# Windowed attention: another order of the subtraction, the query tiles and the preparation, and key strips loaded straight into the tile that is read

## The edit

GpSimd subtracts the maximum of unit t + 2 in step t, not of unit t + 3. The four query copies of a group are spread over two steps: at odd t head 0 (ScalarE) and head 2 (GpSimd) of group (t + 5)/2, at even t head 1 and head 3 of group t/2 + 2. The key strips are read by DMA straight into `kT`, which drops `set_keys` and the two `k_strips` tiles; this load waits for the scores of the group that held the tile three groups ago. A sequence is prepared from step 6 of the sequence two ahead of it (before: from step 0 of the one ahead), and the DMA queue's order follows.

```diff
-        q_set, q_set2, k_set = S.count("a_queries_set", NG), S.count("a_queries_set_pool", NG), S.count("a_keys_set", NG)
+        q_set, q_set2 = S.count("a_queries_set", NG, (0, 1)), S.count("a_queries_set_pool", NG, (2, 3))
...
             if n >= 2:
-                eng.wait_ge(q_set.sem, q_set.at(n - 2))
-                eng.wait_ge(q_set2.sem, q_set2.at(n - 2))
-                eng.wait_ge(k_set.sem, k_set.at(n - 2))
-            eng.dma_start(k_strips[n % 2][:], k_rows[s, heads].rearrange("r c d t -> (r c d) t")).then_inc(strip_in[n % 2].sem, 16)
+                eng.wait_ge(q_set.sem, q_set.at(n - 2, 1))
+                eng.wait_ge(q_set2.sem, q_set2.at(n - 2, 3))
+            if n >= RQ:
+                eng.wait_ge(sc_done.sem, sc_done.at(2 * (2 * (n - RQ) + 1) + 1))
+            eng.dma_start(kT[n % RQ][:, PAD:PAD + SEQ].bitcast(F32), k_rows[s, heads].rearrange("r c d t -> (r c d) t")).then_inc(strip_in[n % 2].sem, 16)
...
-                x = copy(dst, src)
-            x.then_inc(q_set.sem if 0 in heads else q_set2.sem)
-
-        def set_keys(eng, n):
-            ...
-            eng.tensor_copy(kT[n % RQ][:, PAD:PAD + SEQ], k_strips[n % 2][:]).then_inc(k_set.sem)
+                copy(dst, src).then_inc(q_set.sem if r < 2 else q_set2.sem)
...
         def sync(eng):
...
-            for s in range(NSEQ):
-                ...
+            for t in range(NU + 2):
+                s, k = t // GU, t % GU
+                more = s + 1 < NSEQ
+                if k == (0 if s >= 1 else 1) and more:
                     store_queries(eng, s + 1)
                     store_keys(eng, s + 1)
                     strips(eng, s + 1, 0)
+                if t >= 2:
+                    store_out(eng, t - 2)
+                if k == 2 and more:
                     store_values(eng, s + 1)
                     load_values(eng, s + 1)
+                if k in (3, 5, 6) and more:
+                    strips(eng, s + 1, {3: 1, 5: 2, 6: 3}[k])
+                if k == 2 and s >= 1:
+                    load_out(eng, s - 1)
...
+        def set_by_pool(eng, n, r, u):
+            eng.wait_ge(sub_done.sem, sub_done.at(u))
+            set_queries(eng, eng.tensor_copy, n, (r,))
+            eng.wait_ge(q_set2.sem, q_set2.at(n, r))
...
             for t in range(NU):
                 s, k = t // GU, t % GU
-                if t + AHEAD < NU:
-                    less_max(eng, t + AHEAD)
-                if t % 2 == 0 and t + 4 < 2 * NG:
-                    eng.wait_ge(sub_done.sem, sub_done.at(t + AHEAD))
-                    set_queries(eng, eng.tensor_copy, t // 2 + 2, (2, 3))
-                    eng.wait_ge(q_set2.sem, q_set2.at(t // 2 + 2))
-                if k == GU - 3 and s + 2 < NSEQ:
+                if t + 2 < NU:
+                    less_max(eng, t + 2)
+                if t == 0:
+                    set_by_pool(eng, 2, 2, 2)
+                n, r = ((t + 5) // 2, 2) if t % 2 else (t // 2 + 2, 3)
+                if n < NG:
+                    set_by_pool(eng, n, r, t + 2)
+                if k == 4 and s + 2 < NSEQ:
                     norm_root(eng, s + 2)
...
-        PLACES = ((("T",), (), ()), (("q",), (), ("k",)), ((), (), ()), (("v",), (), ()), ((), (), ()), (("op",), (), ()), ((), (), ()), ((), (), ()))
+        def prepared(t, place):
+            names = {(0, 0): "T", (1, 0): "q", (1, 2): "k", (2, 0): "v"} if t < 3 else {(6, 0): "T", (7, 0): "q", (7, 2): "k", (1, 0): "v"}
+            s = t // GU + (2 if t % GU >= 6 else 1)
+            name = names.get((t % GU, place))
+            return ((name, s),) if name and s < NSEQ else ()
...
         def scores(eng, u, c):
...
-                eng.wait_ge(q_set.sem, q_set.at(n))
-                eng.wait_ge(q_set2.sem, q_set2.at(n))
-                eng.wait_ge(k_set.sem, k_set.at(n))
+                eng.wait_ge(q_set.sem, q_set.at(n, 1))
+                eng.wait_ge(q_set2.sem, q_set2.at(n, 3))
+                eng.wait_ge(strip_in[n % 2].sem, strip_in[n % 2].at(n // 2, "q"))
...
         def act(eng):
...
-                if t % 2 == 0 and t + 4 < 2 * NG:
-                    set_queries(eng, eng.copy, t // 2 + 2, (0, 1))
+                n, r = ((t + 5) // 2, 0) if t % 2 else (t // 2 + 2, 1)
+                if n < NG:
+                    set_queries(eng, eng.copy, n, (r,))
...
         def dve(eng):
...
-                if t % 2 == 0 and t + 4 < 2 * NG:
-                    set_keys(eng, t // 2 + 2)
```

More of the change, by code:

```diff
@@ L1303, in attention @@
         with ExitStack() as ahead:
-            q_strips, k_strips = ([ahead.enter_context(nc.sbuf_tensor(f"{name}{p}_a", [P, SEQ], F32)) for p in range(2)] for name in ("q_strips", "k_strips"))
+            q_strips = [ahead.enter_context(nc.sbuf_tensor(f"q_strips{p}_a", [P, SEQ], F32)) for p in range(2)]
             tiles = [[ahead.enter_context(nc.sbuf_tensor(f"{name}{r}_a", [P, *shape], F32R)) for name, shape in (("qd", (NB, HG, QB)), ("kT", (PADDED,)))]
@@ L1307, in attention @@
         qd, kT = [t[0] for t in tiles], [t[1] for t in tiles]
-        yield dict(load_weights=load_weights, store_queries=store_queries, store_keys=store_keys, store_values=store_values, strips=strips, set_queries=set_queries, set_keys=set_keys, bias_out=bias_out, clear_group=clear_group, norm_next=norm_next, root_next=root_next,
+        yield dict(load_weights=load_weights, store_queries=store_queries, store_keys=store_keys, store_values=store_values, strips=strips, set_queries=set_queries, bias_out=bias_out, clear_group=clear_group, norm_next=norm_next, root_next=root_next,
                    set_ones=set_ones, set_masks=set_masks, biases_pe=biases_pe, biases_dve=biases_dve,
@@ L1317, in sb @@
             return main.enter_context(nc.sbuf_tensor(name + "_a", shape, dt))
-        sb("groups", [P, 4 * SEQ + RQ * (HG * SEQ + PADDED)])
+        sb("groups", [P, 2 * SEQ + RQ * (HG * SEQ + PADDED)])
         vb = two("vb", [KW, NB + 1, D])
@@ L1354, in sync @@
             strips(eng, 0, 3)
-            for s in range(NSEQ):
[L1356 to L1359, removed]
+            for t in range(NU + 2):
+                s, k = t // GU, t % GU
+                more = s + 1 < NSEQ
+                if k == (0 if s >= 1 else 1) and more:
                     store_queries(eng, s + 1)
-                if s >= 1:
-                    store_out(eng, u - 1)
-                if more:
                     store_keys(eng, s + 1)
[L1365 to L1368, removed]
                     strips(eng, s + 1, 0)
-                    strips(eng, s + 1, 1)
-                store_out(eng, u + 1)
-                if more:
+                if t >= 2:
+                    store_out(eng, t - 2)
+                if k == 2 and more:
                     store_values(eng, s + 1)
                     load_values(eng, s + 1)
[L1375 to L1384, removed]
+                if k in (3, 5, 6) and more:
+                    strips(eng, s + 1, {3: 1, 5: 2, 6: 3}[k])
+                if k == 2 and s >= 1:
+                    load_out(eng, s - 1)
             load_out(eng, NSEQ - 1)
@@ L1394, in pool @@
             set_queries(eng, eng.tensor_copy, 1, (2, 3))
-            eng.wait_ge(q_set2.sem, q_set2.at(1))
+            eng.wait_ge(q_set2.sem, q_set2.at(1, 3))
             for p in range(2):
@@ L1402, in pool @@
             clear_group(eng, 2)
-            for u in range(1, AHEAD):
-                less_max(eng, u)
+            less_max(eng, 1)
             for t in range(NU):
                 s, k = t // GU, t % GU
-                if t + AHEAD < NU:
-                    less_max(eng, t + AHEAD)
-                if t % 2 == 0 and t + 4 < 2 * NG:
-                    eng.wait_ge(sub_done.sem, sub_done.at(t + AHEAD))
-                    set_queries(eng, eng.tensor_copy, t // 2 + 2, (2, 3))
-                    eng.wait_ge(q_set2.sem, q_set2.at(t // 2 + 2))
-                if k == GU - 3 and s + 2 < NSEQ:
+                if t + 2 < NU:
[6 more added lines that the diff above has]
+                if k == 4 and s + 2 < NSEQ:
                     norm_root(eng, s + 2)
@@ L1416, in pool, with projected @@
                     norms.root(eng, s - 1)
-                if k == 1 and s + 1 < NSEQ:
+                if k == 0 and s >= 1 and s + 1 < NSEQ:
                     bias_out(eng, s + 1)
-        PLACES = ((("T",), (), ()), (("q",), (), ("k",)), ((), (), ()), (("v",), (), ()), ((), (), ()), (("op",), (), ()), ((), (), ()), ((), (), ()))
+                if t == 1:
+                    bias_out(eng, 1)
+        def prepared(t, place):
[3 more added lines that the diff above has]
+            return ((name, s),) if name and s < NSEQ else ()
+        def projected(t):
+            s = t // GU - 1
+            return (s,) if t % GU == 5 and 0 <= s < NSEQ - 1 else ()
         def project_pe(eng, s):
@@ L1540, in pe @@
                         weigh(eng, t - 1, 1)
[L1541 to L1545, removed]
+                    for name, seq in prepared(t, place):
```

(29 more changed lines are left out.)

## The computation

```python
def _L1_attn_ref(x, Wqkv, bqkv, Wout, bout):
    H, WIN = 16, 64                                   # d = 8 features per head
    ...
    qkv = (x @ Wqkv.T + bqkv).reshape(B, S, 3, H, d).transpose(2, 0, 3, 1, 4)
    ...
    scores = jnp.einsum('bhncd,bhnld->bhncl', qc, kb) / np.sqrt(d).astype(np.float32)
    band = (j >= c) & (j < c + WIN)
    scores = jnp.where(band, scores, -jnp.inf)
    attn = jax.nn.softmax(scores, axis=-1)
    o = jnp.einsum('bhncl,bhnld->bhncd', attn, vb).reshape(B, H, S, d)
    ...
    return o @ Wout.T + bout

x = x + _L1_attn_ref(_layernorm(x, axis=-1), ...)
```

## Baseline

| | |
|---|---|
| median of 3 executions | 1940.8 us (1937.64 to 1947.4) |
| the profiled execution's own time | 1944.51 us |
| its span in the profile | 1942.8 us |
| granted TensorE clock, mean over the span | 0.928 |
| TensorE busy, share of the span | 87% |
| VectorE, ScalarE, GpSimd busy | 67%, 55%, 62% |
| attention's score matmuls (L1451), first to last start | 1333.4 to 1701.2 us |

### One profiled run, no edit

How to read it: one execution, slowest core, us unless ns; L and a number is a source line. 1 busy time by engine, 2 the same in 40 slices (tenths; PEclk the granted TensorE clock), 3 DMA queues, 4 the chain that set the end, 5 groups by cost and what they waited for, 6 DMA issues and landing times. The chain is left out here.

```text
span 1942.8 us, 40247 instructions
## 1 busy us (share of the span) xinstructions
PE 1692.8 (87%) x14217; PEld 1452.9 (75%) x14217; DVE 1292.6 (67%) x2980; ACT 1076.6 (55%) x1947; POOL 1200.5 (62%) x1189
## 2 busy tenths in 40 slices
PE   7998998999999899886879999997777776789999
PEld 6887776778878778765668878886666666778887
DVE  2358988888888878889874374435555656546443
ACT  3476767667676576666645543434555555453442
POOL 4248786878878678798967164655444444325664
PEclk9999999999999899998899999997677778789999
DMA  5023333223323233222315011124444444301113
GB/s 145 1 85 103 117 97 102 92 89 115 102 97 112 78 117 97 94 90 80 98 39 147 6 50 38 47 74 147 113 121 123 112 117 134 85 24 43 45 49 103
DMA packets 141088, 171.22 MB, mean 88 GB/s; under 512 B 32246, under 2 KB 76316, under 8 KB 140892
## 3 DMA queue, kind: packets, MB, share of 16 engines
q1 hardware_dynamic: 133852, 153.06, 26.2%
q0 software_dynamic: 7040, 15.60, 2.5%
HBM read 116.30 MB, written 52.30 MB: 87 GB/s over the span
## 5 line engine op out<-in xcount | busy, mean ns | idle before, releaser
L833 POOL TENSOR_TENSOR db<-du_m,bt 128x512 f32<-128x512 f32 x256 | 329.1, 1287 | 117.2 <-DVE bank L838 116.5
L838 DVE TENSOR_TENSOR_SCAN bank<-bank,db 128x512 f32<-128x512 f32 x256 | 312.6, 1221 | 18.3 <-ACT bank L823 17.8
L864 POOL TENSOR_TENSOR y_m<-y_m,ph 128x512 f32<-128x512 f32 x240 | 313.3, 1306 | 1.9 <-DVE ph L853 1.9
L823 ACT ACTIVATE bank<-dt_m,a_neg 128x512 f32<-128x512 f32 x256 | 176.4, 689 | 85.6 <-DVE ph L853 78.9
L1390 POOL TENSOR_TENSOR s_a<-s_a,mx_a 128x768 f32<-128x768 f32 x64 | 94.0, 1471 | 183.0 <-DVE mx_a L1465 182.5
L1451 PE MATMUL bank<-kT_a,qd_a 128*128 128x96 f32 x512 | 97.5, 348 | 95.2 <-POOL qd_a L1268 88.7
L853 DVE TENSOR_TENSOR ph<-bank,ct 128x512 f32<-128x512 f32 x240 | 165.9, 691 | 9.4 <-POOL y_m L864 1.2
L1451 PEld LDWEIGHTS bank<-kT_a,qd_a 128*128 128x128 f32 x512 | 87.8, 257 | 102.3 <-issue 91.1
L1484 ACT COPY pT_a<-bank 96x512 f32<-96x512 f32 x128 | 71.5, 582 | 140.0 <-PE bank L1477 139.2
L1460 DVE SCALAR_TENSOR_TENSOR s_a<-bank,band_a 128x384 f32<-128x384 f32 x128 | 68.1, 552 | 66.4 <-PE bank L1451 65.9
L375 PEld LDWEIGHTS bank<-dn,hf2b 128*128 128x128 f32 x680 | 91.0, 196 | 16.0 <-DVE x_all L437 8.3
(11 more groups left out here) (475 smaller groups left out, 4827.4 us busy)
## 6 DMA issues: line engine op xcount, KB each, us to landing
bt<-bc_rows SPq DMA_DIRECT2D x128, 256.0 KB, 3.5
ct<-bc_rows SPq DMA_DIRECT2D x128, 256.0 KB, 3.4
sorted<-zero_row SPq DMA_DIRECT2D x64, 288.0 KB, 3.9
k_strips_a<-k_rows SPq DMA_DIRECT2D x32, 256.0 KB, 3.1
q_strips_a<-q_rows SPq DMA_DIRECT2D x32, 256.0 KB, 3.8
q_rows<-q_hi_a SPq DMA_DIRECT2D x16, 256.0 KB
q_rows<-q_lo_a SPq DMA_DIRECT2D x16, 256.0 KB
k_rows<-k_hi_a SPq DMA_DIRECT2D x16, 256.0 KB, 3.4
```

Source lines behind the costliest of these rows:

```text
L823: eng.activation(DH[J % 2][:], dt[s % 2][:, j % NH, :], ACT.Exp, scale=a_neg[:, j % NH, j // NH:j // NH + 1]).then_inc(da_done.sem)
L833: eng.tensor_tensor(db[J % RD][:], du[s % 2][:, j % NH, :], bt[N % RB][:], ALU.mult).then_inc(db_done.sem)
L838: eng.tensor_tensor_scan(DH[J % 2][:], DH[J % 2][:], db[J % RD][:], 0.0, ALU.mult, ALU.add).then_inc(hs_done.sem)
L864: eng.tensor_tensor(y[s % 2][:, j % NH, :], y[s % 2][:, j % NH, :], ph[J % RP][:], ALU.add).then_inc(ys_done.sem)
```

## Forecast, written ahead of the run

The prediction took TensorE as the attention's busiest engine, idle ahead of the score matmuls mostly for GpSimd's query copy. Its sum: 92.5 - 22 - 5 + 3 = 68 us, so 1940.8 - 68 = about 1873 us, range 1842 to 1908.

## Measured

Faster: a run takes 4.2% less time than it did.

| | before | after |
|---|---|---|
| median | 1944.1 us (4 runs) | 1862.8 us (4 runs, 1853.5 to 1865.4) |
| the profiled execution's own time | 1944.5 us | 1860.6 us |
| its span | 1942.8 us | 1858.4 us |
| granted TensorE clock, whole span | 0.928 | 0.955 |
| TensorE, VectorE, ScalarE, GpSimd busy, us | 1692.8, 1292.6, 1076.6, 1200.5 | 1652.9, 1260.3, 1073.2, 1196.9 |

The ratio of after to before is 0.9576, with a 95% interval of 0.9528 to 0.9623: faster by about 81 us. (A fourth execution moved the median of before from 1940.8 to 1944.1 us.)

The account below looks back on a forecast made before the run.

Parts of the forecast that it names:

- the 65.5 forecast: TensorE's idle time in the attention: 92.5 us goes, and new waits of 22 us and 5 us come instead.
- The chain through GpSimd: Ahead of the attention's score matmuls: 88.7 us of TensorE waits end with GpSimd's query copy; nearly all should go.
- The clock: TensorE's granted clock in the attention: a better clock would add little, put at 3 us of gain.
- ScalarE's copy at the end of an even step: Head 1's query copy in the attention: TensorE then waits 0.7 us per group, 22 us for 32 groups.
- a shortage at the start: First sequence: its queries are needed one step sooner with no earlier preparation, costing once about 5 us.
- gives nothing more: VectorE's 35 us of key copies in the attention were beside the path; beyond a 3.8 us wait, no gain.
- One copy instead of two: GpSimd's query copies in the attention: one, not two, now follows the subtraction, part of cutting the 88.7 us chain.
- The way to the other side: Strips late from the shared queue's new order while the clock sinks: 12 us per sequence, 1955 us; slower had chance 0.04.

## Afterwards

### Why the forecast's direction and range held, and its terms did not

The main cause: TensorE bounds the attention, and in the kernel before it stood idle about 3.3 us per group of two units, until GpSimd had set the queries behind a subtraction of the unit just scored. With the subtraction a unit earlier, the keys brought by DMA and the sequences prepared sooner, that wait is gone, 88.7 us in all, and other waits of 55 us are left or new. With most of its long waits gone TensorE is also granted the higher clock more of the time, 0.85 instead of 0.73. The stretch of the scores fell from 368 to 283 us: 39 us less idle time, and 46 us less for the same 4984 matmuls. The whole kernel went from 1944.1 to 1862.8 us. The forecast was 1873 us, 1842 to 1908, from a gain of 68 us. That the total came so near is in part luck: in the stretch of the scores the idle time fell by 39 us, not by the 65.5 forecast, and the matmuls became 46 us shorter, not 3, and these two misses go opposite ways.

**The chain through GpSimd was read rightly.** Its 88.7 us went to nothing, and with the subtraction alone put back into the changed kernel 65.2 us of it returned and the kernel took 1909.1 us.

**The clock was the term that was mis-sized most.** The forecast gave it 3 us, since one stretch of 48 us had a clock of 0.64 and 36.0 us busy, another 0.79 and 35.1 us. But the rows' counts say that the first did 534 matmuls in its time and the second 679: 67 ns against 52 ns each, the mean over all their kinds. Busy time alone hid that: two stretches of 48 us with nearly the same busy time differed by a quarter in the work done. The measured term is 46 us, 274.3 to 228.3 us for the same matmuls. That TensorE's standing still costs the clock, without any other part of the change, is shown by the kernel before with seven spare matmuls run ahead of each group's first scores and every wait left in place (GpSimd still held it for 46.0 us beyond them): its clock rose from 0.73 to 0.88 over 1340 to 1600 us and it took 1903.1 us beside 1942.7. The sum of the idle time does not settle the clock by itself, though. These two rows are the stretch of the scores with nearly the same idle time, first of the kernel before with the subtraction alone moved, then of the changed kernel with the subtraction alone put back:

```profile
1330.30:1677.90 347.60, 274.44 (x4986) 240.09 (x4986) 216.92 (x480) 185.34 (x352) 160.89 (x178) 0.72 0.43 123
```

```profile
1332.10:1665.80 333.70, 258.91 (x4986) 226.08 (x4986) 190.71 (x449) 185.01 (x352) 160.81 (x178) 0.77 0.45 128
```

With 73 and 75 us of idle time the same matmuls took 274.4 and 258.9 us, and in the kernel before, with 93 us idle, 274.6. Twenty microseconds less idle time brought nothing back where the waits only passed from GpSimd to VectorE. How the waits must lie for the clock to rise is open.

Within the changed kernel the two levels stand side by side. This is its timeline, TensorE alone (start, length, line, count, idle time before):

```profile
1363.74 1.10 PE L1445 MATMUL bank<-kT_a,qd_a 128*128 128x96 f32 x8
1364.67 1.06 PE L1471 MATMUL bank<-ident,s_a 128*96 128x128 f32 x8
1365.57 0.27 PE L1509 MATMUL bank<-ident,o_a 128*64 128x128 f32 x1
1365.77 0.74 PE L1492 MATMUL bank<-vb_a,pT_a 96*32 96x16 f32 x64
1369.87 1.94 PE L1445 MATMUL bank<-kT_a,qd_a 128*128 128x96 f32 x8 [3.37 <-ACT qd_a L1269]
1371.61 1.92 PE L1471 MATMUL bank<-ident,s_a 128*96 128x128 f32 x8
...
1376.32 1.04 PE L1471 MATMUL bank<-ident,s_a 128*96 128x128 f32 x8
```

Eight score matmuls take 1.10 us; after 3.37 us without work the same eight take 1.94 and the transposes 1.92 instead of 1.06; in the next step the transposes take 1.04 again. The granted clock as a share of full speed, the number behind the last bracket, was 1.00 before the wait, 0.50 behind it, and 1.00 again:

```profile
1363.00:1366.00 3.00, 3.00 (x111) 2.71 (x112) 2.77 (x14) 0.91 (x3) 0.00 (x0) 1.00 0.52 165
1369.90:1371.60 1.70, 1.70 (x8) 1.70 (x9) 0.54 (x1) 0.78 (x1) 1.54 (x5) 0.50 0.54 157
1376.30:1378.00 1.70, 1.70 (x75) 1.50 (x73) 1.34 (x2) 1.70 (x4) 1.62 (x2) 1.00 0.64 175
```

The Trainium skill (TensorE: Matmul & The Clock Gate, "What's actually happening") says that TensorE's clock passes through a gate that a monitor sets by how busy it has been, with 1.2 and 2.4 GHz as its only states. The trace agrees: 1.00 and 0.50 are these two, and the lengths are in the ratio of 1.8. So this wait of 3.37 us cost its own length and about 1.7 us more in these two groups of matmuls.

**The idle terms were partly mis-sized and partly missed.** ScalarE's copy at the end of an even step was put at 22 us, 0.7 for each of 32 groups, and a shortage at the start at 5 us. Together they measured 32.7 us in 30 waits. Two of these, 3.33 and 3.37 us, stand in the first 36 us behind copies that had waited for strips, and are put to the shortage here; the other 28 come to 26.0 us, 0.9 each. So both terms were near. The projection of a finished sequence was not in the sum at all: it waits for a load that stands on the DMA queue behind the values' store and loads, and with shorter steps it came 20.3 us late, where in the kernel before it was late by 1.0 us. Moving that projection one step on took the kernel to 1842.4 us, 17 to 20 us less.

**The order that "gives nothing more" was wrong as a general statement.** The forecast put VectorE's key copies beside the path. Alone they are: keys by DMA gave 3 us. But with the subtraction moved and the key copies kept, TensorE waited 49.5 us for them and the kernel gained 25 us, 20 of them in the stretch of the scores; with both parts it gained 55. Likewise the sooner preparation gave 0.5 us alone (not distinguishable from nothing) and, on top of those two, 25 to 27 us (1887.9 to 1861.2 us, with the copies in pairs in both). The trace puts that down to the query strips, which then come in time: GpSimd's wait for them fell from 35.5 to 7.6 us, and TensorE's for GpSimd from 48.1 to 2.1 us.

**One copy instead of two was worth nothing that could be measured.** The forecast counted it as part of the gain. With the copies back in pairs the kernel took 1861.2 us beside the 1862.8 us of the whole change.

**The way to the other side did not come.** The forecast's way to a slower kernel was late strips and a sinking clock at once, with 1955 us; its own terms, 12 us for each of seven sequences on top of 1873, give 1957. The strips were late in the changed kernel too, 38.3 us of GpSimd's waits, but no score matmul waited for GpSimd, and the clock rose. With the preparation left as it was and the other two parts in, late strips did hold TensorE, and that kernel took 1887.9 us.

The later projection shows the price of a wait once more. Its own wait fell by 15.6 us, but ScalarE's grew by 6.9, so the stretch of the scores lost 8.7 us of idle time, and its matmuls took 5.6 us less (283.0 to 268.7 us in all); some 4 us of the difference between the profiled executions lie ahead of the attention's scores, where nothing was changed. What stays open: a third strip buffer was not tried, though in the best kernel, 1834.5 us with ScalarE's copy earlier and the projection later, the query copies wait 56.1 us (GpSimd) and 39.6 us (ScalarE) for strips; and the shares of the preparation's place and of the queue's new order were not measured apart.

### What to carry to other kernels

When the engine that bounds a stage stands idle, price the wait twice: its own length, and the slower clock of the matmuls behind it. But look for what takes its place, because moving a wait from one engine to another can leave the clock where it was. And compare stretches by busy time per instruction, not by busy time. A wait covers the ones that are a little shorter, so a chain must be followed to the second and third releaser (VectorE's key copy, then the strips) before one part is called worthless: the parts of this change gave 25, 3 and 0.5 us alone and about 80 together. After such a gain, look at the loads that stand behind others on one DMA queue: here, once the steps were shorter, the load of the output strips came 20.3 us late where it had been late by 1.0.

### What was not expected of the hardware

- Spare matmuls in the gaps made the kernel faster by 40 us (1942.7 to 1903.1 us), without any wait taken away.
- One idle stretch of 3.37 us was followed by matmuls at half the clock (0.50 instead of 1.00; 1.94 us for eight that took 1.10 before it).
- With 20 us less idle time, spread over GpSimd's and VectorE's waits, the same matmuls still took 274 us, at a clock of 0.72.
- Moving one load ahead of the values' store and loads on the DMA queue cost 12 to 14 us (1834.5 to 1848.6 us). The queue then stood 11.7 us for output stores to land instead of 1.9; how that became TensorE's longer wait for GpSimd's copies is not shown.
